# A gated delta-rule stage: lengths kept per token, the decay chain on GpSimd, and scan and inner products by halves

## The diff under test

The key and query tiles are no longer scaled. Squares are summed per token into 32 columns, and one over the root is taken there with Ln and Exp. The key lengths enter through the identity that the scan adds (`irep`) and through beta (`bk`); the query lengths enter in the output's norm (`rq`, `rq2`). The small projection for decays and betas comes first, its chain runs on GpSimd, key tiles are projected before query tiles, and scan, weights and inner products are done in two halves of 1024 columns (even and odd heads) between the later projections and convolutions. Decays and betas are spread over the blocks by small products on TensorE. `project`, `tap`, `conv` and `silu` do to tile `MS[i]` what the loops before did to tile m. In stage D a 128x2 constant is loaded instead of a 128x128 one.

```diff
+        MS = (2, 3, 0, 1, 4, 5, 6, 7)
         def _(pool):
+            pool.wait_ge(z["u"], 1)
+            pool.tensor_tensor(u[:, :, :], u[:, :, :], c.row("e_dt").unsqueeze(1).to_broadcast([P, NT, HG]), ALU.add
+                               ).then_inc(z["u"], 1)
...
+            pool.tensor_scalar(po[:, :, :], z2[:, :, :], 1 / 15, LOG1P[0], ALU.mult, ALU.add).then_inc(z["po"], 1)
+            for i, k in enumerate(LOG1P[1:] + [1.0]):
+                pool.wait_ge(z["po"], 2 * i + 1)
+                pool.tensor_tensor(po[:, :, :], po[:, :, :], z2[:, :, :], ALU.mult).then_inc(z["po"], 1)
+                pool.wait_ge(z["po"], 2 * i + 2)
+                pool.tensor_scalar(po[:, :, :], po[:, :, :], k, None, ALU.add).then_inc(z["po"], 1)
...
+            pool.tensor_tensor(sp[:, :, :], sp[:, :, :], ea[:, :].unsqueeze(1).to_broadcast([P, NT, HG]), ALU.mult
+                               ).then_inc(z["g"], 1)
             pool.tensor_copy(x_[:, :, :], i2[:, :].unsqueeze(1).to_broadcast([P, NB, S])).then_inc(z["initx"], 1)
+            pool.wait_ge(z["rss"], 1)
+            pool.tensor_tensor(bk[:, :, :], beta, rk, ALU.mult).then_inc(z["bk"], 1)
+            for r in range(2):
+                pool.tensor_tensor(irep[:, 16 * r:16 * r + 16, :].rearrange("p (t c) n -> p t c n", c=2),
+                                   i2[:, :].unsqueeze(1).unsqueeze(1).to_broadcast([P, NT, 2, S]),
+                                   rk.rearrange("p t (c r) -> p r t c", r=2)[:, r, :, :].unsqueeze(3).to_broadcast([P, NT, 2, S]),
+                                   ALU.mult).then_inc(z["irep"], 1)
         def _(act):
+            def inverse_lengths(g, src):
+                act.activation(lss[:, g, :, :], src, ACT.Ln, scale=1.0 if g else 64.0, bias=eps[:, 1 - g:2 - g]).then_inc(z["lss"], 1)
+                act.wait_ge(z["lss"], 2 - g)
+                act.activation(rss[:, g, :, :], lss[:, g, :, :], ACT.Exp, scale=-0.5).then_inc(z["rss"], 1)
+            tap(0)
+            act.wait_ge(z["g"], 1)
+            act.activation(dec[:, :, :], sp[:, :, :], ACT.Exp, scale=-1.0).then_inc(z["dec"], 1)
+            tap(1)
+            silu(0)
+            squares(0)
+            tap(2)
+            silu(1)
+            squares(1)
+            tap(3)
+            act.wait_ge(z["eps"], 2)
+            act.wait_ge(z["ss"], 1)
+            inverse_lengths(1, bank[0][:, 0:32].rearrange("p (t h) -> p t h", h=HG))
+            silu(2)
+            tap(4)
+            silu(3)
+            tap(5)
+            silu(4)
+            tap(6)
+            silu(5)
+            tap(7)
+            silu(6)
+            silu(7)
+            squares(2)
+            squares(3)
+            for t in range(NT):
+                act.wait_ge(z["gproj"], t + 1)
+                act.activation(gate[:, t, :, :].rearrange("p h n -> p (h n)"), bank[t], ACT.Silu).then_inc(z["gate"], 1)
+            act.wait_ge(z["ssq"], 1)
+            inverse_lengths(0, bank[0][:, 0:32].rearrange("p (t h) -> p t h", h=HG))
         def _(dve):
-                dve.reciprocal(pp, cv[:, 1, :, :].rearrange("p b s -> p (b s)")).then_inc(z["rrec"], 1)
-                dve.wait_ge(z["rrec"], m + 1)
-                dve.tensor_tensor(qkv[:, m, :], qkv[:, m, :], pp, ALU.mult).then_inc(z["qk"], 1)
...
+            def decays(r):
+                dve.wait_ge(z["dabc"], r + 1)
+                dve.wait_ge(z["irep"], r + 1)
+                dve.tensor_tensor_scan(half(dt, r), ps[:, 0:1024], half(irep, r), 0.0, ALU.mult, ALU.add).then_inc(z["scan"], 1)
+                dve.wait_ge(z["scan"], r + 1)
+                dve.wait_ge(z["dbbc"], r + 1)
+                dve.tensor_tensor(half(dts, r), half(dt, r), ps[:, 1024:2048], ALU.mult).then_inc(z["dts"], 1)
+            def weighted(r):
+                dve.wait_ge(z["dts"], r + 1)
+                dve.wait_ge(z["kk"], r + 1)
+                dve.tensor_tensor(half(lT, r), half(dts, r), ps[:, 0:1024], ALU.mult).then_inc(z["lT"], 1)
+                dve.wait_ge(z["kq"], r + 1)
+                dve.tensor_tensor(half(aT, r), half(dt, r), ps[:, 1024:2048], ALU.mult).then_inc(z["aT"], 1)
+            for i in range(4):
+                conv(i)
+            for r in range(2):
+                decays(r)
+                conv(4 + r)
+                weighted(r)
+            conv(6)
+            conv(7)
...
+            dve.tensor_tensor(oss[:, :], oss[:, :], rq2[:, :, :].rearrange("p t h -> p (t h)"), ALU.mult).then_inc(z["oss2"], 1)
...
+            dve.tensor_tensor(ors[:, :], orr[:, :], rq.rearrange("p t h -> p (t h)"), ALU.mult).then_inc(z["ors"], 1)
         def _(pe):
+            def lengths(g, done):
+                for t in range(NT):
+                    for cc in range(2):
+                        a = pe.matmul(bank[0][:, 4 * t + 2 * cc:4 * t + 2 * cc + 2], sq[:, cc, t * P:(t + 1) * P], hm[:, :],
+                                      start=True, stop=True)
+                a.then_inc(done, 1)
+            def spread(val, eye, at, r, done):
+                for t in range(NT):
+                    for cc in range(2):
+                        for b2 in range(2):
+                            rows = slice(64 * b2, 64 * b2 + 64)
+                            a = pe.matmul(ps[rows, at + S * (2 * t + cc):at + S * (2 * t + cc + 1)],
+                                          val[rows, t, 2 * cc + r:2 * cc + r + 1].to_broadcast([S, S]), eye[rows, :],
+                                          start=True, stop=True, tile_position=(64 * b2, 64 * b2))
+                a.then_inc(done, 1)
...
+            for i in range(4):
+                project(i)
+            pe.wait_ge(z["sq"], 2)
+            pe.wait_ge(z["conv"], 1)
+            lengths(1, z["ss"])
+            for r in range(2):
+                if r == 0:
+                    pe.wait_ge(z["dec"], 1)
+                    pe.wait_ge(z["lss"], 1)
+                else:
+                    pe.wait_ge(z["lT"], 1)
+                spread(dec, i2z, 0, r, z["dabc"])
+                project(4 + 2 * r)
...
+                spread(bk, i2, 1024, r, z["dbbc"])
+                if r == 0:
+                    project(5)
+                pe.wait_ge(z["qkv"], 4)
+                pe.wait_ge(z["scan"], r + 1)
+                inner(2, 0, r, z["kk"])
+                pe.wait_ge(z["dts"], r + 1)
+                inner(0, 1024, r, z["kq"])
+            project(7)
...
+            pe.wait_ge(z["sq"], 4)
+            pe.wait_ge(z["gate"], 1)
+            lengths(0, z["ssq"])
+            pe.wait_ge(z["gate"], NT)
+            pe.wait_ge(z["lss"], 2)
```

More of the change, by code:

```diff
@@ L1213, in _ @@
                 sp.dma_start(t[:, :, :], c.d[n].rearrange("(k p) n -> p k n", p=P)).then_inc(z["weights"], 16)
-            for t, n in ((c.e_i2, "i2"), (c.e_i2z, "i2z"), (c.e_ones, "ones64")):
+            for t, n in ((c.e_i2, "i2"), (c.e_i2z, "i2z"), (c.e_half, "half")):
                 sp.dma_start(t[:, :], c.d[n]).then_inc(z["weights"], 16)
@@ L1503, in stage_e @@
         gw = c.dv[:, :, :, :].rearrange("p t e (a n) -> p t (e a) n", n=VD)
-        u, nabs, ex, den, rden, zz, z2, po, re, sp, dec, beta = (
-            sb(n, [P, NT, HG]) for n in "u nabs ex den rden zz z2 po re sp dec beta".split())
+        u, re, nabs, ex, zz, z2, po, sp, dec, bk, rq2 = (
+            sb(n, [P, NT, HG]) for n in "u re nabs ex zz z2 po sp dec bk rq2".split())
+        den = sb("den", [P, 2, NT, HG])
+        rden = sb("rden", [P, 2, NT, HG])
+        eb = sb("eb", [P, NT, HG])
+        lss = sb("lss", [P, 2, NT, HG])
+        rss = sb("rss", [P, 2, NT, HG])
+        rq, rk, beta = rss[:, 0, :, :], rss[:, 1, :, :], rden[:, 1, :, :]
         ea = sb("ea", [P, HG])
@@ L1516, in stage_e @@
         osd = sb("osd", [P, NB])
+        orr = sb("orr", [P, NB])
         ors = sb("ors", [P, NB])
@@ L1520, in stage_e @@
         pairs_of = lambda flat: flat.rearrange("p (a n) -> p a n", n=P)
-        abd = (pairs_of(ht[:, :, :].rearrange("p k n -> p (k n)")), pairs_of(i2rep[:, :, :].rearrange("p a n -> p (a n)")))
+        abd = (pairs_of(ht[:, :, :].rearrange("p k n -> p (k n)")), pairs_of(irep[:, :, :].rearrange("p a n -> p (a n)")))
         xbd = (pairs_of(h[:, :, :].rearrange("p t n -> p (t n)")), pairs_of(wqkv[:, :, :].rearrange("p k n -> p (k n)")))
         l2 = ln_sems(sem, "l2")
-        z = sems("eps i2rep proj conv qkv gate gw ab u nabs ex den rden zz "
-                 "z2 po lp re sp ea g dec beta da dabc scan db dbbc dts sq ss root rrec qk kk lT aT lm bdz abd y yout zx xx tap xt0 "
-                 "xt vt bv dl de o osq oss osv osd ors on og ogt ogs enc x1 xs f2 b2 gel xout initx")
+        z = sems("eps proj tap part conv qkv gproj gate gw ab u eb ea re nabs ex den rden zz z2 po lp sp g dec sq ss ssq lss rss bk rq2 "
+                 "irep initx dabc dbbc kk kq scan dts lT aT lm bdz abd y yout zx xt0 xt vt bv dl de o osq oss oss2 osd orr ors on "
+                 "og ogt ogs enc x1 xs f2 b2 gel xout")
         block = ctx.enter_context(nc.Block())
@@ new lines, in _ @@
```

(206 more changed lines are left out.)

35 lines of the change are left out of this document (17 added, 18 removed).

## The computation

```python
def _l2norm(x):
    return x * jax.lax.rsqrt(jnp.sum(x * x, -1, keepdims=True) + EPS)      # EPS = 1e-6
...
    def step(S, inp):
        q_t, k_t, v_t, g_t, b_t = inp
        S = S * jnp.exp(g_t)[..., None, None]
        kv = jnp.einsum('bhk,bhkv->bhv', k_t, S)
        delta = (v_t - kv) * b_t[..., None]
        S = S + k_t[..., :, None] * delta[..., None, :]
        o = jnp.einsum('bhk,bhkv->bhv', q_t, S)
        return (S, o)
...
    q = _causal_conv_silu(h @ Wq, conv_q_w).reshape(b, t, H, Kd)
    k = _causal_conv_silu(h @ Wk, conv_k_w).reshape(b, t, H, Kd)
    v = _causal_conv_silu(h @ Wv, conv_v_w).reshape(b, t, H, Vd)
    q = _l2norm(q) * Kd ** (-0.5)
    k = _l2norm(k)
    g = -jnp.exp(A_log) * jax.nn.softplus(h @ Wa + dt_bias)
    beta = jax.nn.sigmoid(h @ Wb)
    o = _gated_delta_rule(q, k, v, g, beta)
    gate = (h @ Wg).reshape(b, t, H, Vd)
    o = _rmsnorm(o, o_norm_w) * jax.nn.silu(gate)
    x = x + o.reshape(b, t, VAL_DIM) @ Wo
```

## Where the time went without the edit

| what | before |
|---|---|
| time, median of 3 | 884.33 us (883.62 to 888.43) |
| the profiled execution: time, span | 884.7 us, 882.7 us |
| TensorE busy | 679.4 us (77% of the span) |
| VectorE busy | 461.6 us (52%) |
| ScalarE busy | 331.7 us (38%) |
| GpSimd busy | 128.1 us (15%) |

### Its profile

The page is one execution under the profiler, slowest core; times in us unless marked ns, Lnnn a source line. Parts: engine busy times, 40 slices in busy tenths (PEclk is TensorE's granted clock), DMA queues, the critical chain, the costliest instruction groups (busy, mean ns, idle before and its releaser), DMA issues. The chain is left out here.

```text
span 882.7 us, 18261 instructions
## 1 busy us (share of the span) xinstructions
PE 679.4 (77%) x7350; PEld 509.5 (58%) x7350; DVE 461.6 (52%) x926; ACT 331.7 (38%) x879; POOL 128.1 (15%) x161
## 2 busy tenths in 40 slices
PE   3778887788999999957777874459986753499980
PEld 2566665564566666735653431159986643389970
DVE  5437877665345554236874959785666452001111
ACT  1245553353354445415864562002214141134430
POOL 1011112203000000022343040050000202100003
PEclk9789998999999999967998986678998985599995
DMA  6910000005200000031000000000000027771103
GB/s 175 359 37 2 1 1 1 1 14 183 45 1 2 1 1 1 1 97 28 1 3 1 0 0 1 0 2 2 0 2 1 1 74 251 280 262 37 40 33 95
DMA packets 33861, 45.00 MB, mean 51 GB/s; under 512 B 7776, under 2 KB 28768, under 8 KB 33664
## 3 DMA queue, kind: packets, MB, share of 16 engines
q1 hardware_dynamic: 29568, 34.42, 11.9%
q0 software_dynamic: 2064, 7.74, 2.5%
q10 hardware_dynamic: 2160, 1.89, 0.7%
HBM read 36.30 MB, written 7.73 MB: 50 GB/s over the span
## 5 line engine op out<-in xcount | busy, mean ns | idle before, releaser
L392 ACT ACTIVATE a_pr<-a_bank,a_nms 128x160 f32<-128x160 f32 x128 | 49.2, 392 | 59.1 <-DVE a_nms L722 56.6
L858 PE MATMUL a_bank<-ident,a_pr 128*80 128x128 f32 x256 | 41.4, 289 | 25.8 <-DVE a_pt L698 23.3
L2008 ACT ACTIVATE f_hb<-f_bank,cols 128x128 f32<-128x128 f32 x96 | 35.3, 368 | 55.5 <-PE f_bank L2125 50.3
L858 PEld LDWEIGHTS a_bank<-ident,a_pr 128*80 128x80 f32 x256 | 26.0, 124 | 46.4 <-ACT a_pr L392 31.9
L2125 PE MATMUL f_bank<-f_xts,f_w 128*128 x384 | 50.3, 288 | 0.8 <-DVE f_xts L2078 0.8
L2125 PEld LDWEIGHTS f_bank<-f_xts,f_w 128*128 128x128 f32 x384 | 48.9, 203 | 1.7 <-issue 1.2
L628 DVE TENSOR_REDUCE a_negmx<-a_bank 128x2 f32<-128x320 f32 x64 | 30.4, 475 | 33.3 <-PE a_bank L850 33.3
L698 DVE COPY a_pt<-a_bank 80x512 f32<-80x512 f32 x60 | 41.0, 683 | 10.3 <-PE a_bank L858 9.7
L2135 PE MATMUL f_bank<-f_w,f_hb 128*128 128x256 f32 x192 | 44.0, 383 | 0.0
L1603 ACT ACTIVATE xnorm<-e_ps 128x512 f32<-128x512 f32 x20 | 11.9, 597 | 81.3 <-PE e_ps L1834 81.3
L2135 PEld LDWEIGHTS f_bank<-f_w,f_hb 128*128 128x128 f32 x192 | 36.1, 193 | 4.5
(11 more groups left out here) (356 smaller groups left out, 1565.7 us busy)
## 6 DMA issues: line engine op xcount, KB each, us to landing
f_w<-in_f_w SPq DMA_DIRECT2D x16, 1024.0 KB, 9.5
a_ct<-in_ctxt SPq DMA_DIRECT2D x15, 160.0 KB, 4.7
rows<-in_rows SPq DMA_DIRECT2D x1, 2120.0 KB, 10.4
slots_x<-a_zero POOLq DMA_DIRECT2D x1, 1920.0 KB, 8.3
slots_y<-a_zero POOLq DMA_DIRECT2D x1, 1920.0 KB, 12.6
f_xs<-slots_x ACTq DMA_DIRECT2D x13, 128.0 KB, 2.1
slots_y<-f_yb POOLq DMA_DIRECT2D x12, 128.0 KB, 2.0
x<-in_x SPq DMA_DIRECT2D x2, 512.0 KB, 5.0
```

Of the source, the lines that this page charges most:

```text
L392: i = act.activation(pr[:, p, j, k, :], s_bank[j][:, k * KW:(k + 1) * KW], ACT.Exp, bias=nms[:, p, j, k:k + 1], accum_out=rsum[:, p, 2 * j ...
L858: m = pe.transpose(dst[0:HK, (2 * k + a) * P:(2 * k + a + 1) * P], pr[:, p, j, k, a * HK:(a + 1) * HK], c.ident[:, :])
L2008: act.activation(hb[:, m, :], bank[m % 4][:, 0:P], ACT.Gelu, bias=c.col("f_b1", e * FC + m)).then_inc(z["act"], 1)
```

## Forecast, written ahead of the run

VectorE was taken to bound the front through one serial chain: 41 us of its work plus 10, 12 and 9 us make 72 instead of 114 us. That saves 42, or 40 after the longer norm: likeliest 844 us, range 828 to 860.

## Timing with the edit

The edit saved 4.0% of the run time.

The changed kernel takes 850.66 us (median of 4 runs, 848.96 to 851.49) where the kernel before took 885.82 us in the same comparison: a ratio of 0.960, 95% interval 0.9564 to 0.9635, so 35.2 us less.

A forecast was written before the change was run, and what follows sets the result against it.

The forecast's parts named there:

- one serial chain: Front of the stage, 114 us: VectorE bounds it through convolutions, then roots, reciprocals and products in turn with ScalarE and TensorE.
- its reciprocals and their round trips: Normalising in the old front: four reciprocals of 26.2 us go, with their four products and the square roots' round trips.
- The sum: New front, first projection to first product of the inverse: 72 us instead of 114, a saving of 42.
- VectorE's own work of 41 us: VectorE in the new front: convolutions of 29.93 us, scan of 4.42 us and three products stay, some 41 us.
- Before the first convolution: Start of the new front: 10 us added because the small projection now leads.
- waits between the halves: New front: 12 us added for waits between halves, on GpSimd's decay chain and on the identity scaled by key lengths.
- Behind the last convolution: End of the new front: 9 us added for last SiLU, query squares, eight gate evictions and query lengths.
- The longer output norm: Output norm: gives a little back, so the saving is 40 us instead of 42.
- The risk that GpSimd's chain and the convolutions wait for one another: Front: if some 70 steps each wait 1.22 us, 85 us come back, about 930 us; chance of slower 0.03.
- The other risk, a low clock of TensorE between the halves: Projections between the halves: TensorE's mean clock of 0.64 in a gappy stretch may slow them; no size in us given.

## Looking back

### Why the prediction was right, and where its sum was off

The main cause of the 35.2 us (885.82 to 850.66 us) is that keys and queries are no longer normalised tile by tile. With that part alone in the old kernel, the front, from the stage's first product to the first product of the inverse, went from 113.97 to 93.81 us, 20.2 of the 31.1 us that the whole change took from it, and the kernel took 861.63 us against 886.78 us. The rest of the change (order, halves, spreads by small products, decay chain on GpSimd) gave the other 10.9 us; with scan and weights put back behind all convolutions 5.8 us of them were lost again, and the remaining 5 us were not taken apart. Where the decay chain runs made no difference that shows: put back on VectorE the kernel took 851.98 us.

Point by point:

- That VectorE bounds the old front by one serial chain, and that its reciprocals and their round trips leave it, was right: its busy time in the front fell by 42.0 us (88.34 to 46.33 us). The round trips matter beside the reciprocals: with only the four reciprocals taken out of the old kernel, 26.2 us of work, the front became just 10.5 us shorter in one run, because the square of a tile, its sum and its root still followed one another and a tile took 4.8 to 5.9 us, against 7.9 us with its reciprocal.
- The sum put the new front at 72 us; it is 82.9 us. The step that failed is that it was a sum of VectorE's work and of its waits, with TensorE's work taken to fit in between. TensorE was busy for 75.6 us of the old front, at the clocks it got there, and is for 78.4 us of the new one, 95% of it. Of the old time, by the rows below, 21.5 us leave: sums over channels, 12.0 us, and decays and betas spread by ones, 5.9 and 3.6 us. In their place come 19.2 us of small products (9.2 us for the lengths, 10.0 us for the spreads), and the work that stays goes from 54.5 to 60.9 us. Halving TensorE's projection of the value tiles made the changed front 6.0 us shorter; taking 9.6 us of VectorE's work out of it gave only 2.6 us.

```profile
L1798 PE MATMUL e_ps<-e_cv,e_ones 128*128 128x512 f32 x16 | 12.0, 889 | 15.3 <-ACT e_cv L1593 15.3
...
L1804 PE MATMUL e_ps<-e_h,e_ones 128*128 128x512 f32 x8 | 5.9, 897 | 11.2 <-DVE e_qkv L1687 11.2
L1825 PE MATMUL e_ps<-e_qkv 64*64 64x64 f32 x256 | 5.6, 260 | 3.6 <-DVE e_dts L1696 2.5 <-DVE d_k L1691 1.1
...
L1810 PE MATMUL e_ps<-e_dts,e_ones 128*128 128x512 f32 x8 | 3.6, 592 | 0.0
```

- A part of that growth is a price of the halves themselves. The key-key and query-key products took 8.1 us where the old kernel ran all 256 in 5.6 us: 128 of them took 3.9 us by halves and 2.14 us in the old kernel, both at a granted clock of 1.00. In the old code even and odd heads alternate from one product to the next, and in a half they do not; that this is the reason was not tested.
- Each term carries a piece of the miss. VectorE's own work of 41 us was right (41.8 us for convolutions, scan and products). Before the first convolution 10 us were put and 14.4 us measured, and TensorE's clock is the difference: the small projection took 7.0 us at a granted clock of 0.50, 361 ns a matmul, where the old kernel ran it behind the large projections at 1.00, in 3.6 us; from the first tile's projection to its first tap it then took 7.55 us, against 6.34 us. For waits between the halves 12 us were put and 15.1 us measured, 13.4 us of them on spreads by TensorE, which stood behind the key lengths or a projection. The identity scaled by the key lengths was ready just before the first of these spreads ended (503.9 and 504.0 us), so that wait had two ends. Behind the last convolution 9 us were put and 11.6 us measured: TensorE finished the gates' projection only then, and the query lengths came after it.
- The longer output norm was put at some 2 us. From the first product of the inverse to the end it is 295.8 us after and 296.2 us before, and 294.8 to 298.2 us over the seven profiles with the same number of expert tiles, so a cost of that size would not show.
- The risk that GpSimd's chain and the convolutions wait for one another did not come: the first taps took 1260 ns on average, 1258 ns before, and the chain's steps 0.22 to 0.30 us. What did wait in the old kernel was an operation with both inputs in SBUF, the engines' working memory (1224 ns for 32 columns beside a GpSimd product, 190 ns between two of them); a tap reads one input from PSUM, where TensorE puts its products. The Trainium skill, "SBUF — State Buffer", section "SBUF: two separate sides", says that a VectorE operation with two SBUF inputs and a GpSimd operation that reads SBUF lock each other out of a shared pair of ports. The trace agrees on both sides: in the kernel with the lengths per token alone, two VectorE spreads of 128x1024 with both inputs in SBUF took 5.77 us beside a GpSimd product, and 2.36 us without one.
- The other risk, a low clock of TensorE between the halves, came only at their start: the first spread took 3.68 us at 0.50, a later one 2.08 us at 1.00, and the four projections there took 3.7 to 4.1 us each. Over the 41.6 us with the halves the mean clock was 0.92. The low clock cost more in front, in the 14.4 us before the first convolution, with a mean of 0.57.
- The total came out at 850.66 us where 844 us was put: of a saving of 40 us the front gave 11 less than its 42, and the 2 us of the norm and about 4 us outside the front went the other way. Those 4 us are not explained by the change: with the same code ahead of it the stage started anywhere from 468.6 to 475.3 us. That the total came this close is in part luck: with the front's miss alone the forecast would have been some 855 us.

### What to carry to other kernels

Before a chain is taken off one engine, sum for every other engine the work that it keeps in the same stretch and the work that the change gives it: the largest of these sums, at the clock that it will get, is about the least that the stretch can take. Here TensorE kept 54.5 us in the rows before the change and got small products that then took 19.2 us, together already more than the 72 us that were forecast. A slow operation in a loop across engines hides the others' round trips, so its own time is not what its removal gives. A normalisation by a value per token could here move past the products into a small tensor, which took the slow operation and its round trips out together.

### What the runs showed of the hardware

- A reciprocal of 128x1024 float32 on VectorE took 6558 ns, 5.4 times a product of the same shape (1220 ns). Ln and Exp of 32 columns took 0.29 and 0.23 us on ScalarE, behind a table load of 1.28 us each. The Trainium skill, "ScalarE: Activation LUTs", section "Table sets: the hidden batching unit", names a set that holds both functions and counts one load for Ln and then Exp; in this kernel each of the two pairs took two loads of 1283 ns, and the measurement decides.
- The same 32 products of 128x128 weights with 2 columns took 6.96 us at a granted clock of 0.50 (1.2 GHz), after TensorE had been idle for 4.17 us, in the kernel with the lengths per token alone, and 3.63 us at 1.00 (2.4 GHz) right behind the gates' projection in the changed kernel. The key lengths of the changed kernel, 32 such products behind a pause of 0.83 us, began at 1.00, fell to 0.50 in their course and took 5.57 us. So the price of many small products went with the clock they got, from 3.63 to 6.96 us.
- Products of 64x64 by 64 columns, 128 of them, took 2.14 us in the old kernel, where even and odd heads alternate, and 3.9 us in the changed one, where a run of them stays with one kind; the granted clock was 1.00 in both. The cause was not tested.
